# A four-layer gated cross-attention block: where the gates' tanh stands, how the first weight tiles are awaited, and matmuls on the identity in the early waits

## The edit

The list of steps at the start is reordered: the tanh of the gates stands after the first half of the second weight tile, the two high halves of the first tile follow each other, and the context's transposes and the spreads move. Three groups of 8, 10 and 6 matmuls on the identity are added on TensorE; the first waits for the identity's transfer. For the first query tile of each attention layer, the first LoRA tile, the router's tile and the first gate tile of the last feed-forward, the matmuls wait for the weights' high part by halves, then do high activation x low weight (each half awaited by itself), and low activation x high weight last.

```diff
-START = """LN:a0 TURN:a0 hi GATES hi lo SPREAD:a0 lo TURN:ctx hi SPREAD:ctx hi lo hi"""
+START = """LN:a0 WARM:q1:8:9 TURN:a0 hi hi lo WARM:q1:8:10 TURN:ctx SPREAD:a0 WARM:q1:6:11 lo SPREAD:ctx hi GATES hi lo hi"""
...
+            def halves(name):
+
+                i = tile_at[name]
+                return dict(w_hi=[at("act", ("HI", i, h), "hi") for h in range(2)], w_lo=[at("dve", ("LO", i, h), "lo") for h in range(2)])
+
+            def by_halves(out, rows, columns, w_hi, w_lo, lhs_hi=None, lhs_lo=None):
+
+                n = len(rows)
+                pe.wait_ge(act_done, w_hi[0])
+                for a, b in ((0, 0), (0, 1), (1, 0)):
+                    for k in range(n):
+                        if b and k in (0, n // 2):
+                            pe.wait_ge(dve_done, w_lo[2 * k // n])
+                        if a and k == 0 and lhs_lo is not None:
+                            pe.wait_ge(dve_done, lhs_lo)
+                        if not a and not b and k == n // 2:
+                            pe.wait_ge(act_done, w_hi[1])
+                            if lhs_hi is not None:
+                                pe.wait_ge(act_done, lhs_hi)
+                        mm = pe.matmul(out, rows[k][a], columns[k][b], start=a == b == k == 0, stop=a == 1 and k == n - 1)
+                return mm
...
             def warm(step):
 
-                _, name, n, _ = step
+                _, name, n, place = step
+                if place == 9:
+                    pe.wait_ge(loaded["ident"], 16)
                 bank_free(step, name)
...
             def queries(step):
...
-                w, w_lo = tile_hi(("q", lay, g))
                 o, n = "q%d" % (g % 2), G * HD[lay]
                 bank_free(step, o)
+                if g == 0:
+                    w = splitv[tile_at["q", lay, g] % SPLIT_SLOTS]
+                    by_halves(bank[o][:, 0:n], latents(), [[w[:, a, k * n:(k + 1) * n] for a in range(2)] for k in range(KC)],
+                              **halves(("q", lay, g)), **latents_in).then_inc(pe_done, one(step, "made"))
+                    return
+                w, w_lo = tile_hi(("q", lay, g))
```

More of the change, by code:

```diff
@@ L316, in step_of @@
     kind, *rest = word.split(":")
+    if kind == "WARM":
+        return (kind, rest[0], int(rest[1]), int(rest[2]))
     return (kind, *(int(r) if r.isdigit() else r if r == "ctx" or len(r) == 1 else (r[0], int(r[1])) for r in rest))
@@ L788, in from_latents @@
             def from_latents(step, name, o, n, last=True, part=slice(3)):
-                w, w_lo = tile_hi(name)
                 latents_in = transposed(("f", 1 if "1" in step[0] else 2))
@@ L792, in from_latents @@
                     bank_free(step, o)
+                if step[0] in ("LORA1", "ROUTE2"):
+                    w = splitv[tile_at[name] % SPLIT_SLOTS]
+                    by_halves(bank[o][:, 0:n], latents(), [[w[:, a, k * n:(k + 1) * n] for a in range(2)] for k in range(KC)],
+                              **halves(name), **latents_in).then_inc(pe_done, one(step, "made"))
+                    return
+                w, w_lo = tile_hi(name)
                 three(bank[o][:, 0:n], latents(), [[w[:, a, k * n:(k + 1) * n] for a in range(2)] for k in range(KC)], last=last, part=part,
@@ L913, in gate3 @@
                 latents_in = transposed(("f", 3))
-                w, w_lo = tile_hi(("gate3", m))
                 o, n = GATE_BANKS[m % 3], 2 * gate_columns(m)
                 bank_free(step, o)
+                if m == 0:
+                    w = splitv[tile_at["gate3", m] % SPLIT_SLOTS]
+                    by_halves(bank[o][:, 0:n], latents(), [[w[:, a, k * n:(k + 1) * n] for a in range(2)] for k in range(KC)],
+                              **halves(("gate3", m)), **latents_in).then_inc(pe_done, one(step, "made"))
+                    return
+                w, w_lo = tile_hi(("gate3", m))
                 three(bank[o][:, 0:n], latents(), [[w[:, a, k * n:(k + 1) * n] for a in range(2)] for k in range(KC)], **latents_in, rhs_lo=w_lo
```

## The program it belongs to

```python
x = x + tanh(g_xattn[0]) * L0_xattn(layernorm(x), ctx, ...)   # 32 heads, 4 key/value heads of 128
x = x + tanh(g_ffn[0])   * L0_ffn(layernorm(x), ...)          # int8-like quantized SwiGLU
x = x + tanh(g_xattn[1]) * L1_xattn(layernorm(x), ctx, ...)   # rotary, 32 heads, causal
x = x + tanh(g_ffn[1])   * L1_ffn(layernorm(x), ...)          # 8 LoRA experts, soft routing
x = x + tanh(g_xattn[2]) * L2_xattn(layernorm(x), ctx, ...)   # 16 heads of 96
x = x + tanh(g_ffn[2])   * L2_ffn(layernorm(x), ...)          # top-2 router, rank-16 LoRA
x = x + tanh(g_xattn[3]) * autocorrelation(layernorm(x), ctx) # lags by Fourier transform
x = x + tanh(g_ffn[3])   * L3_ffn(layernorm(x), ...)          # SwiGLU, inner width 1376
```

## The kernel as it stood

| what | us |
|---|---|
| median of 3 runs (lowest, highest) | 336.53 (336.41, 336.57) |
| the profiled execution's slowest core, span | 334.3 |
| spans of the 8 cores in it | 331.1 to 334.3 |
| TensorE busy | 299.1 (89%) |
| VectorE busy | 257.9 (77%) |
| ScalarE busy | 201.8 (60%) |
| granted TensorE clock, 14.0 to 19.3 us | 1.00 |
| bytes moved | 68.10 MB, mean 204 GB/s |

### Its profile

One profiled execution on the slowest core, in us unless ns is written; L12 is line 12 of the kernel. 1 busy time (PEld: TensorE's weight loads), 2 busy tenths in 40 slices (PEclk: granted clock), 3 DMA queues, 4 the chain that ended last, 5 costly groups with the idle time before them and its releaser, 6 DMA issues.

```text
span 334.3 us, 4678 instructions; the slowest of 8 cores (331.1 to 334.3 us)
## 1 busy us (share of the span) xinstructions
PE 299.1 (89%) x1614; PEld 247.3 (74%) x1614; DVE 257.9 (77%) x448; ACT 201.8 (60%) x408; POOL 43.2 (13%) x38
## 2 busy tenths in 40 slices
PE   1499999999999788989999988989899989987995
PEld 0378888878888676877888877779887657945883
DVE  3568668988798979899998768684786587984893
ACT  1678577689964364656977971545787446301670
POOL 0000111111301132234443100000013010000000
PEclk9999999999999985999999999999999999999999
DMA  6999999998379714739986552654655623200000
GB/s 174 321 322 322 349 334 350 337 312 286 142 259 300 286 76 158 252 143 324 334 298 248 191 175 97 202 185 155 234 179 199 253 93 125 97 0 0 3 0 31
DMA packets 11111, 68.10 MB, mean 204 GB/s; under 512 B 1360, under 2 KB 1744, under 8 KB 4048
## 3 DMA queue, kind: packets, MB, share of 16 engines
q1 hardware_dynamic: 11088, 67.81, 59.7%
HBM read 67.54 MB, written 0.26 MB: 203 GB/s over the span
## 4 chain that ended last, share of the span: by engine, by line
PE 57%; DVE 21%; ACT 11%; issue 5%; DMA 3%; POOL 2%; SPq 0%; ACTq 0%; DVEq 0%; POOLq 0%
PE bank_q L590 18%; PE bank_o L590 16%; DVE split L1146 6%; PE bank_s L590 5%; ACT prob L1024 4%; PE bank_v L739 3%; DMA gates_sb<-in_gates 3%; PE bank_s L718 3%; ACT split L955 3%; DVE bias L1268 2%; PE bank_p L727 2%; ACT OT L955 1%; POOL qn L1491 1%; DVE x_sb L1140 1%; POOL prob L1507 1%
## 5 line engine op out<-in xcount | busy, mean ns | idle before, releaser
L1146 DVE TENSOR_TENSOR split<-raw,split 128x1024 fp32r<-128x1024 f32 (+3 forms) x130 | 149.3, 1182 | 18.7 <-ACT split L955 18.3
L955 ACT ACTIVATE split<-raw 128x1024 fp32r<-128x1024 f32 (+3 forms) x130 | 123.6, 1001 | 14.5 <-PE bank_o L590 7.8
L590 PE MATMUL bank_q<-split,zT 128*128 128x512 f32 (+2 forms) x312 | 80.3, 408 | 6.0 <-ACT split L955 2.1
L590 PEld LDWEIGHTS bank_q<-split,zT 128*128 128x128 f32 x312 | 59.1, 197 | 19.9 <-ACT zT L955 3.1
L590 PE MATMUL bank_o<-split,OT 128*128 128x512 f32 (+1 forms) x240 | 60.9, 403 | 0.8 <-ACT OT L955 0.8
L590 PEld LDWEIGHTS bank_o<-split,OT 128*128 128x128 f32 (+1 forms) x240 | 44.0, 189 | 10.7 <-issue 1.2
L1507 POOL TENSOR_TENSOR prob<-prob,sinv 128x512 f32<-128x512 f32 (+1 forms) x20 | 18.3, 914 | 173.8 <-DVE sinv L1277 173.8
L1024 ACT ACTIVATE prob<-bank_s,bias 128x128 f32<-128x128 f32 (+1 forms) x80 | 26.6, 346 | 21.1 <-DVE bias L1268 20.9
L1491 POOL TENSOR_TENSOR qn<-rotary 128x512 f32<-128x512 f32 x9 | 19.2, 2137 | 27.7 <-DVE rotary L1231 25.4
L739 PE MATMUL bank_v<-PT,V 128*128 128x256 f32 (+1 forms) x80 | 20.7, 381 | 1.4 <-DVE OT L1284 1.4
L718 PE MATMUL bank_s<-KT,QT 128*128 128x128 f32 (+2 forms) x160 | 20.7, 272 | 0.0
(11 more groups left out here) (195 smaller groups left out, 352.7 us busy)
## 6 DMA issues: line engine op xcount, KB each, us to landing
raw<-in_weights SPq DMA_DIRECT2D x54, 1024.0 KB, 7.8
raw<-in_weights SPq DMA_DIRECT2D x7, 768.0 KB, 4.7
inv<-in_ffn SPq DMA_DIRECT2D x1, 1152.0 KB, 23.5
four<-in_fourier SPq DMA_DIRECT2D x1, 896.0 KB, 9.5
rope_sb<-in_rope SPq DMA_DIRECT2D x1, 512.0 KB, 20.4
raw<-in_weights SPq DMA_DIRECT2D x1, 512.0 KB, 4.3
raw<-in_weights SPq DMA_DIRECT2D x1, 384.0 KB, 4.1
route_sb<-in_route SPq DMA_DIRECT2D x1, 324.0 KB, 7.9
```

The lines of the kernel that those rows point to most:

```text
L590: mm = pe.matmul(out, lhs[i][a], rhs[i][b], start=first and i == a == b == 0, stop=last and i == len(lhs) - 1 and (a, b) == passes[2][:2])
L955: act.activation(dst, src, ACT.Copy, **scaled).then_inc(act_done, one(step, event))
L1146: dve.tensor_tensor(w[:, 1, half(i, h)], raw[i % RAW_SLOTS][:, half(i, h)], f(w[:, 0, half(i, h)]), ALU.subtract).then_inc(dve_done, one(s ...
```

## On the chip

Run time went down by 0.53%.

| | before | changed |
|---|---|---|
| median of 12 runs (lowest, highest), us | 336.22 (335.58, 336.57) | 334.15 (333.06, 336.51) |
| ratio to before, 95% interval | | 0.9947 [0.9929, 0.9965] |
| the same two, measured again later: medians, us | 336.50 | 334.17 |
| ratio to before, 95% interval | | 0.9933 [0.9914, 0.9952] |
| profiled execution, slowest core, us | 334.3 | 331.8 |

What follows compares the result with a forecast made beforehand. The prediction took TensorE to set the pace where the change acts, with the chain of waits on it. It summed 1.5 (start) + 0.8 (gate tile) + 0.2 (router) = 2.5 us, so 336.5 - 2.5 = 334.0 us, range 332.7 to 335.5.

Steps and rivals of the forecast that it cites:

- 0.8 for the gate tile: Last feed-forward: 4 TensorE matmuls done first fill a 0.95 us idle wait for zT's low part; 0.8 us kept.
- 0.2 for the router: Router: the same gap as at the gate tile, 0.28 us, is filled; 0.2 us kept.
- the other groups show no such wait: Matmul groups other than the last feed-forward's first 4 and the router: no wait for a low part, so no gain counted.
- The start was priced at 2.0 us with 1.5 kept: Kernel start: values' matmuls begin 2.0 us earlier; VectorE's splits take back some, leaving 1.5 us.
- The forecast of 17.1 us for the start of the values' matmuls: Start: ScalarE's seven steps, about 7.2 us from 9.87, let the values' matmuls begin about 17.1 instead of 19.04 us.
- the warming a condition of the gain: Start: if 24 warming matmuls bring TensorE's full rate, queries run from about 12.1 us and end near 16.1.
- VectorE's splits: After the start: these splits move up by under a microsecond and take back some of the 2.0 us, leaving 1.5.
- The way to a slower kernel: Moved idle stretches drop the granted clock in more places; two 12-matmul groups cost some 2 us each, about 338 us; slower 0.05.

Runs made afterwards that it cites:

- the four of the first session: Against the kernel before: later tiles only, ratio 0.9932; start only, 0.9966; warming matmuls only, 1.0012; changed kernel without warming, 0.9922.

## Looking back

### Why the time was as forecast, and two terms of it were not

The kernel took 334.15 us against 336.22 before; 334.0 was forecast. The time fits, in part by luck: a start that was priced too high and later tiles that were priced too low cancelled each other.

- The main cause. The gain comes from the tiles of the later stages, where TensorE now multiplies by the weights' low part while VectorE still makes the low part of the activations. With that part alone all cores were 1.97 us shorter on average (standard error 0.2), beside 2.44 us for the change without its warming in the same session and 2.12 us for the whole change in another. The traces place 0.94 us at the first gate tile, 0.30 at the first queries of layer 2, 0.16 at the router and about 0.5 at the first queries of layer 1, and at each of the four the weight loads' wait for the activations' low part is gone or shorter.
- The forecast counted 1.0 us for this part: 0.8 for the gate tile and 0.2 for the router. Both mechanisms were right, and the router gave 0.16. The gate tile gave 0.94, but only part of its wait was filled: the weight loads had waited 1.38 us for the activations' low part, more than the 0.95 us of the matmuls' row, and still wait 0.44 us.
- The step "the other groups show no such wait" was wrong. The first query group of layer 2 did wait: its weight loads stood idle 0.35 us for zT's low part, though the matmul row beside them showed no gap. The Trainium skill, page "Perfetto Trace Analysis", section "Tensor Engine Instruction (MATMUL, LD_WEIGHTS)", says that the profiler's time for TensorE's instructions is a model and not a measurement. The trace agrees in so far as a matmul of this group is written 0.34 us long while the next begins 0.18 us after it, so that a late one leaves little or no gap. The group took 2.68 us before and takes 2.37 now, the same 12 matmuls at the same clock. The first query group of layer 1 waited too, on other cores than the one that the forecast read: 0.23 to 1.38 us on 18 of 24 cores in the three traces without the new order of passes, 0.48 us in the mean of all 24, against 0.02 us in the five traces with it. That is the size of the 0.5 us gained there, which scatters as the granted clock is 0.50, 1.2 GHz, for part of this group on most cores.
- The start was priced at 2.0 us with 1.5 kept. It gave 0.84 us when changed alone (with the warming), and about 0.5 us, with a standard error of 0.2, on top of the later tiles (330.94 us without the warming against 331.41 us with the later tiles alone). In a second session, in whose two traces the clock never stood at 0.81, less than 0.3 us of it was left by 30 us.
- The first fault in that price: it was read from core 6, the slowest of the profile, where the values' matmuls began at 19.04 us. The median core had begun them at 17.80: core 6 had waited 1.55 us for the gates, the other seven 0 to 0.9. The forecast of 17.1 us for the start of the values' matmuls was nearly met, at 16.6 to 17.4 us in five traces, so 1.2 of the expected 2.0 us was a delay that only one core had.
- The second fault: it made the warming a condition of the gain. The warming raises the rate as forecast, 12 matmuls in 3.2 instead of 5.5 us, and is worth nothing that these runs can tell from zero: with it the kernel took 334.17 us, without it 334.01 us on the same chip, and the mean over all cores was 330.56 and 330.57 us. In both, the queries end before the second weight tile has been split, and the values begin 2.2 to 2.3 us after that split begins, which is when the tile lands or shortly after. The start's real gain is that a spread of 1.04 us no longer stands between the two halves of that split.
- Why the gain shrinks: not by VectorE's splits, as forecast. Where the clock does not fall to 0.81, ScalarE holds the copy of the keys behind the split of the sixth tile, whose transfer does not come sooner (it landed at 27.24 us, before at 26.74, in one execution each). So 0.99 us gained at the values are 0.24 us at the next query group.
- The way to a slower kernel, more falls of the granted clock, did not come about. A stretch at 0.81 did appear in the profile of the changed kernel and not in that of before, and looked like the price of the warming. It was not: it is also there without the warming, and with the start left as before the change.

### What to carry to other kernels

Price a gap from all cores, not from the slowest: its gaps are partly its own accident (here 1.2 us of 2.0). When a group of matmuls is made faster, look at what its successor waits for; if that is a transfer, only the order of work between landing and first use counts, and an in-order engine must not hold a copy that others need behind a split that waits for a transfer. Where an operand arrives in parts, put the passes that need the late part last, and look for such waits in the weight loads' rows, on all cores, as the matmuls' rows hid a wait of 0.35 us here on every core and others of up to 0.8 us on some.

### What the runs showed of the hardware

- A granted clock of 0.81, 1.95 GHz, beside the two levels of 1.2 and 2.4. In five profiles (the four of the first session, and the changed kernel's first) it starts between 21 and 29 us on all cores and lasts 3.5 to 15 us, then returns near 100 us. In three of them it also came at 56.6 us, and in one at 234 us, on cores 0 and 1 alone. Cores share it in pairs (0 and 1, 2 and 3, and so on), with equal lengths to 0.1 us: 15.1, 15.1, 14.0 and 9.6 us in the changed kernel's first profile. With it, the keys' 48 matmuls took 6.58 us against 5.80 without. The Trainium skill, page "TensorE: Matmul & The Clock Gate", section "Seeing it yourself", describes a limit on peak current that takes a whole die to 13/16 of 2.4 GHz when several of its cores run dense matmuls. The level agrees with the trace. That it holds while the load lasts does not: TensorE was 98% busy from 22 to 32 us at 0.81, 99% busy from 38 to 54 us at 1.00.
- Whether it shows goes with the session or its chip, not with the kernel: in the first session the mean granted clock of the kernel before was 0.977 over 25 executions, in the second, on another chip, 0.989 over 11, and there neither profiled kernel had it. So a profile of one kernel with it and one without it must not be read as a difference between the kernels.
- Warming does not keep the clock up by itself: with the warming in the old order, a wait of 2.25 us behind the queries brought 0.50 back on three of eight cores.
- The record of the granted clock begins, in all eight profiles, with an entry at 1.00, and the views print 1.00 ahead of it too, where TensorE ran at half that rate. This first entry stands at 13.0 to 20.0 us on the 32 cores of the four kernels without warming and at 7.2 to 10.8 us on the 32 with it. On core 0 of before it is at 17.0 us: the query matmuls begin 0.43 us apart up to 16.9 us, and 0.23 us apart from 17.2 us.
